# Inverse norms of queries and keys: refined on GpSimd or on VectorE

## What was changed

The Newton step moves from VectorE's list to GpSimd's, between the rotation and the scaling of the tile. It has four linked instructions there instead of three. The written-out orders of steps 16 to 18 are dropped, with all engines' loops running on instead, and some operations of the last steps stand in another order.

```diff
@@ vector engine
-            def inverse_norms(e):
-                if live(e):
-                    need(dve, "a_rsq", e)
-                    for name in ("g_qn0", "g_qn1", "g_kn0", "g_kn1"):
-                        need(dve, name, e - 2)
-                    link(V.tensor_tensor(nq_a, nq_g, nq_y, ALU.mult))
-                    link(V.scalar_tensor_tensor(out=nq_b, in0=nq_a, scalar=-0.5, in1=nq_y, op0=ALU.mult, op1=ALU.mult))
-                    V.scalar_tensor_tensor(out=rk[e % 2], in0=nq_b, scalar=1.5, in1=nq_y, op0=ALU.add, op1=ALU.mult)\
-                        .then_inc(S["v_rs"], 1)
...
-            for n in range(0, 16):
+            for n in range(0, 19):
...
                 scores_below_max(n - 1, 1)
-                if n:
-                    inverse_norms(n)
                 if n:
                     rotary_queries(n, 1)
...
@@ gpsimd engine
+            def link(ins):
+                chained[0] += 1
+                ins.then_inc(g_ch, 1)
+                pool.wait_ge(g_ch, chained[0])
+
+            def inverse_norms(e):
+                if live(e):
+                    need(pool, "a_rsq", e)
+                    link(G.tensor_tensor(nq_a, nq_g, nq_y, ALU.mult))
+                    link(G.tensor_tensor(nq_b, nq_a, nq_y, ALU.mult))
+                    link(G.tensor_scalar(nq_a, nq_b, -0.5, 1.5, ALU.mult, ALU.add))
+                    G.tensor_tensor(rk[e % 2], nq_a, nq_y, ALU.mult).then_inc(S["v_rs"], 1)
...
-            for n in range(0, 17):
+            for n in range(0, 20):
...
                 keys_rotated(n - 1, 0)
                 queries_rotated(n - 1, 0)
+                inverse_norms(n - 1)
                 normed_queries(n - 1, 0)
                 normed_keys(n - 1, 0)
                 probabilities(n - 2, 1)
                 queries_rotated(n - 1, 1)
...
@@ tensor engine, last steps (the orders of the other engines change in the same way)
-            for n in range(0, 16):
+            for n in range(0, 19):
...
-            scores(18, 1)
+            normed_by_channel(17)
             windows(19)
-            normed_by_channel(17)
+            up(17)
+            gate(17)
+            keys_by_channel(19, 0)
+            queries_by_channel(19, 0)
             output(18, 0)
-            gate(17)
-            queries_by_channel(19, 0)
-            up(17)
-            keys_by_channel(19, 0)
```

More of the change, by code:

```diff
@@ L281, in program @@
         s_out = sem("s_out")
-        v_ch = sem("v_ch")
+        v_ch, g_ch = sem("v_ch"), sem("g_ch")
         a_sig, v_silu, t_mod, v_mod = sem("a_sig"), sem("v_silu"), sem("t_mod"), sem("v_mod")
@@ L884, in _ @@
                 down(n - 2, 2)
[L887 to L958, removed]
             probs_by_key(17, 1)
@@ L966, in _ @@
             output(17, 1)
+            probs_by_key(18, 0)
             keys_by_channel(18, 1)
-            probs_by_key(18, 0)
             keys(19, 1)
             ffn_tokens(17)
+            scores(18, 1)
             values(18, 0)
-            scores(18, 1)
+            normed_by_channel(17)
             windows(19)
-            normed_by_channel(17)
+            up(17)
+            gate(17)
+            keys_by_channel(19, 0)
+            queries_by_channel(19, 0)
             output(18, 0)
-            gate(17)
-            queries_by_channel(19, 0)
-            up(17)
-            keys_by_channel(19, 0)
-            down(17, 0)
-            down(17, 1)
             probs_by_key(18, 1)
@@ L984, in _ @@
             values(18, 1)
+            down(17, 0)
+            down(17, 1)
             down(17, 2)
             queries_by_channel(19, 1)
+            keys_by_channel(19, 1)
             output(18, 1)
-            keys_by_channel(19, 1)
             probs_by_key(19, 0)
@@ L993, in _ @@
             normed_by_channel(18)
+            gate(18)
+            probs_by_key(19, 1)
+            up(18)
+            values(19, 1)
             output(19, 0)
[L995 to L998, removed]
             output(19, 1)
+            ffn_tokens(19)
             down(18, 0)
             down(18, 1)
-            ffn_tokens(19)
             down(18, 2)
@@ L1271, in _ @@
                 exp_tables(n - 2)
[L1274 to L1342, removed]
             key_squares(19, 0)
@@ L1348, in _ @@
             queries_kept(18, 1)
+            probs_kept(18, 0)
             keys_kept(18, 1)
-            probs_kept(18, 0)
             key_squares(19, 1)
             variance_root(17)
+            norm_roots(19)
             values_kept(18, 0)
-            norm_roots(19)
             ffn_normed(17)
@@ L1357, in _ @@
             gelu_tables(17)
+            gelu(17, 2)
             gelu(17, 1)
-            gelu(17, 2)
             gelu(17, 0)
@@ L1371, in _ @@
             variance_root(18)
+            exponentials(19, 1)
             values_kept(19, 0)
-            exponentials(19, 1)
             ffn_normed(18)
@@ L1748, in _ @@
             own_masked(1, range(13, 14))
-            inverse_norms(0)
+            rotary_queries(0, 1)
             own_masked(1, range(14, NT))
-            rotary_queries(0, 1)
             rotary_keys(0, 1)
@@ L1792, in _ @@
                 ffn_residual(n - 2)
[L1795 to L1824, removed]
-            attention_residual(15)
@@ L1826, in _ @@
-            query_norms(17, 0)
-            ffn_statistics(15)
-            key_norms(17, 1)
-            query_norms(17, 1)
-            inverse_deviation(15)
-            ffn_normalised(15)
-            guarded_norms(17)
-            score_maxima(16, 1)
-            scores_below_max(16, 1)
-            inverse_norms(17)
-            rotary_keys(17, 1)
-            rotary_queries(17, 1)
-            inverse_sums(16, 1)
-            hidden_gated(15, 1)
-            hidden_gated(15, 0)
-            hidden_gated(15, 2)
@@ L1842, in _ @@
-            ffn_residual(15)
-            score_maxima(17, 0)
-            scores_below_max(17, 0)
-            rotary_keys(18, 0)
-            key_norms(18, 0)
-            inverse_sums(17, 0)
-            rotary_queries(18, 0)
-            query_norms(18, 0)
-            attention_residual(16)
-            query_norms(18, 1)
-            ffn_statistics(16)
-            key_norms(18, 1)
-            inverse_deviation(16)
-            ffn_normalised(16)
-            guarded_norms(18)
-            score_maxima(17, 1)
@@ L1858, in _ @@
-            scores_below_max(17, 1)
-            inverse_norms(18)
-            inverse_sums(17, 1)
-            rotary_queries(18, 1)
-            hidden_gated(16, 0)
-            hidden_gated(16, 1)
-            hidden_gated(16, 2)
-            ffn_residual(16)
-            rotary_keys(18, 1)
             score_maxima(18, 0)
             scores_below_max(18, 0)
+            key_norms(19, 0)
+            inverse_sums(18, 0)
             rotary_keys(19, 0)
-            inverse_sums(18, 0)
-            key_norms(19, 0)
+            query_norms(19, 1)
@@ L1872, in _ @@
             rotary_queries(19, 0)
+            attention_residual(17)
             query_norms(19, 0)
-            attention_residual(17)
-            query_norms(19, 1)
             ffn_statistics(17)
             key_norms(19, 1)
+            guarded_norms(19)
             inverse_deviation(17)
             ffn_normalised(17)
-            guarded_norms(19)
             score_maxima(18, 1)
             scores_below_max(18, 1)
-            inverse_norms(19)
+            rotary_keys(19, 1)
+            inverse_sums(18, 1)
@@ L1884, in _ @@
             rotary_queries(19, 1)
-            inverse_sums(18, 1)
             hidden_gated(17, 0)
+            hidden_gated(17, 2)
             hidden_gated(17, 1)
-            rotary_keys(19, 1)
-            hidden_gated(17, 2)
             score_maxima(19, 0)
@@ L1900, in _ @@
             inverse_sums(19, 1)
-            hidden_gated(18, 2)
+            hidden_gated(18, 1)
             hidden_gated(18, 0)
-            hidden_gated(18, 1)
             attention_residual(19)
             ffn_statistics(19)
+            hidden_gated(18, 2)
             inverse_deviation(19)
@@ L1932, in scaled_tables @@
                         .then_inc(S["g_tab"], 1)
+            chained = [0]
+            def link(ins):
[9 more added lines that the diff above has]
+                    G.tensor_tensor(rk[e % 2], nq_a, nq_y, ALU.mult).then_inc(S["v_rs"], 1)
             def queries_rotated(e, h):
@@ L1989, in _ @@
                 queries_rotated(n - 1, 1)
-            scaled_tables(17)
-            normed_queries(15, 1)
-            keys_rotated(15, 1)
-            normed_keys(15, 1)
-            probabilities(15, 0)
-            keys_rotated(16, 0)
-            queries_rotated(16, 0)
-            normed_queries(16, 0)
-            normed_keys(16, 0)
-            probabilities(15, 1)
-            queries_rotated(16, 1)
-            keys_rotated(16, 1)
-            normed_keys(16, 1)
-            normed_queries(16, 1)
-            probabilities(16, 0)
-            queries_rotated(17, 0)
-            keys_rotated(17, 0)
```

(25 more changed lines are left out.)

## The computation

```python
x = x + ga * attention(h)                       # softmax over the whole matrix
for i in range(6):
    x = attn_layer(shift_tokens(x), Wqkv[i], q_scale[i], k_scale[i], Wo[i]) + x
    x = ffn_layer(shift_tokens(x), ...) + x

def attn_layer(x, Wqkv, qs, ksc, Wo):
    q, k, v = split(x @ Wqkv)
    q = l2norm(q) * qs                          # t / max(norm(t), 1e-12), per head
    k = l2norm(k) * ksc
    q = q * cos * scale + rotate_half(q) * sin * scale
    k = k * cos / scale + rotate_half(k) * sin / scale
    return local_attention(q, k, v) @ Wo        # windows of 32, looking one window back
```

## Baseline

| what | value |
|---|---|
| time, median of 3 runs | 480.37 us (479.44 to 480.5) |
| profiled execution's own time | 482.16 us |
| its span, slowest core (4) | 480.4 us (others 474.9 to 478.9) |
| TensorE matmul busy | 439.9 us, 92% |
| VectorE busy | 363.2 us, 76%, 947 instructions |
| ScalarE busy | 334.6 us, 70% |
| GpSimd busy | 220.5 us, 46%, 218 instructions |
| chain that ended last | PE 48%, issue 16%, DVE 11%, POOL 9% |
| TensorE busy from 430 to 480 us | 43.02 us of 50 |
| TensorE idle for VectorE's L1680 (150 to 480 us) | 5.2 us, 5 times |
| TensorE idle for GpSimd's L1951 and L1968 (same) | 1.6 and 1.1 us |
| GpSimd's L1951 idle for VectorE's L1606 | 76.5 us |

### Its profile

How to read it: one execution, slowest core, us unless ns; L and a number is a source line. 1 busy time by engine, 2 the same in 40 slices (tenths; PEclk the granted TensorE clock), 3 DMA queues, 4 the chain that set the end, 5 groups by cost and what they waited for, 6 DMA issues and landing times.

```text
span 480.4 us, 10895 instructions; the slowest of 8 cores (474.9 to 480.4 us)
## 1 busy us (share of the span) xinstructions
PE 439.9 (92%) x3594; PEld 322.0 (67%) x3594; DVE 363.2 (76%) x947; ACT 334.6 (70%) x620; POOL 220.5 (46%) x218
## 2 busy tenths in 40 slices
PE   3798999977889999798999999999999999999977
PEld 3364557945557777665867867767776776777766
DVE  5826567677678886878988989888887898789734
ACT  1435767555558787575788788778878878877864
POOL 0000002005386584467567567548656657565700
PEclk9998999999789999799999999999999999999999
DMA  6896430000000200010200021002200100000000
GB/s 174 242 272 201 147 134 1 1 1 0 1 0 14 88 3 2 10 39 10 89 1 3 30 47 70 2 1 56 89 2 2 45 1 3 1 1 2 2 1 18
DMA packets 22003, 21.71 MB, mean 45 GB/s; under 512 B 7230, under 2 KB 19132, under 8 KB 21052
## 3 DMA queue, kind: packets, MB, share of 16 engines
q1 hardware_dynamic: 21516, 20.55, 14.3%
q10 hardware_dynamic: 432, 0.46, 0.4%
HBM read 20.80 MB, written 0.20 MB: 44 GB/s over the span
## 4 chain that ended last, share of the span: by engine, by line
PE 48%; issue 16%; DVE 11%; POOL 9%; SPq 5%; ACT 5%; DMA 4%; DVEq 0%; POOLq 0%; ACTq 0%
PE ps L599 10%; PE ps L441 8%; PE ps L531 6%; PE ps L760 5%; PE ps L702 4%; PE ps L738 4%; POOL arena L1938 3%; DMA arena<-const_own_mask 3%; POOL arena L1951 2%; PE ps L517 2%; PE ps L788 2%; POOL arena L1959 2%; SPq L380 2%; PE ps L556 2%; PE ps L549 2%
## 5 line engine op out<-in xcount | busy, mean ns | idle before, releaser
L441 PE MATMUL ps<-ident,arena 128*128 128x128 f32 x479 | 79.4, 289 | 20.6 <-DMA ident<-const_eye 5.8
L441 PEld LDWEIGHTS ps<-ident,arena 128*128 128x128 f32 x479 | 55.9, 145 | 42.8 <-issue 12.5
L599 PE MATMUL ps<-wqk,xa 128*128 128x512 f32 (+1 forms) x156 | 78.9, 634 | 1.2 <-ACT xa L1098 1.2
L760 PE MATMUL ps<-arena,wvo 128*128 128x128 f32 (+1 forms) x608 | 74.4, 276 | 1.3 <-ACT arena L1177 1.3
L760 PEld LDWEIGHTS ps<-arena,wvo 128*128 128x128 f32 x608 | 71.3, 192 | 3.0 <-ACT arena L1177 2.6
L1951 POOL TENSOR_TENSOR arena<-arena,small 128x512 f32<-128x512 f32 x34 | 35.5, 1044 | 76.5 <-DVE small L1606 76.5
L1944 POOL TENSOR_TENSOR arena<-arena 128x512 f32<-128x512 f32 x40 | 50.8, 1271 | 33.8 <-DVE arena L1574 33.8
L1968 POOL TENSOR_TENSOR arena<-arena,small 128x512 f32<-128x512 f32 (+1 forms) x38 | 36.3, 956 | 41.8 <-DVE small L1648 41.2
L1938 POOL TENSOR_TENSOR arena<-arena 128x512 f32<-128x512 f32 x34 | 43.2, 1272 | 5.5 <-DVE arena L1564 5.0
L1959 POOL TENSOR_TENSOR arena<-arena,small 128x512 f32<-128x512 f32 x40 | 41.8, 1044 | 6.0 <-DVE small L1606 5.0
L702 PEld LDWEIGHTS ps<-KT,QTz 128*64 128x64 f32 x1088 | 35.0, 138 | 8.3 <-issue 7.3
(11 more groups left out here) (144 smaller groups left out, 873.1 us busy)
## 6 DMA issues: line engine op xcount, KB each, us to landing
wqk<-in_L_ffn_Wqkv SPq DMA_DIRECT2D x6, 1024.0 KB, 5.8
w1b<-in_L_ffn_W SPq DMA_DIRECT2D x6, 341.0 KB, 3.2
arena<-const_own_mask SPq DMA_DIRECT2D x1, 1216.0 KB, 13.2
arena<-in_L_attn_x SPq DMA_DIRECT2D x4, 256.0 KB, 7.3
KT<-values_by_channel SPq DMA_DIRECT2D x2, 512.0 KB, 9.8
KT<-in_L_ffn_Wo SPq DMA_DIRECT2D x2, 512.0 KB, 11.3
arena<-values_by_channel SPq DMA_DIRECT2D x2, 512.0 KB, 10.6
arena<-in_L_ffn_Wo SPq DMA_DIRECT2D x2, 512.0 KB, 12.0
```

Source lines behind the costliest of these rows:

```text
L441: return nc.tensor.transpose(o, i, ident[0:n, 0:n])
L599: return mm(o, tokens_in(e, 0)[:, c:], wqk[:, w:w + 512], start=True, stop=True)
L760: last = mm(op[:, c:].rearrange("p (w q) -> p w q", q=W), wvo[:, o:o + P], of_head(j), start=(h == FIRST_OUT and j == 0), stop=(h != FIRST ...
```

## Forecast, written ahead of the run

The prediction took TensorE to bound the kernel from 130 us on. From 480.4 us it subtracted 2 us gained and added 0.5 us for the orders, giving 478.9 us, with a range from 475.5 to 482.0 us.

## On the chip

Slower: a run takes 0.71% more time than it did.

The kernel with the change takes 485.0 us (median of 7 runs, 482.23 to 486.69). The kernel before takes 480.9 us over 7 runs of its own. The ratio is 1.0071 with a 95% interval of 1.0041 to 1.0100, so the change makes the kernel slower by 0.7%, or 3.4 us (the medians are 4.1 us apart). The ratio leaves out one of the seven executions before, which took 498.02 us in a slower state of the chip. The profiled execution of the changed kernel is the quickest of its seven (482.23 us, span 480.4 us), which is why its span equals that of before; it is read here by stages and not by its span.

The account below looks back on a forecast made before the run.

Parts of the forecast that it names:

- TensorE bounds the tiles, with 2 us to give back in the dense stretch: From 130 us on TensorE bounds the 20 tiles; it is busy 97.95 of 100 us between 230 and 330 us.
- 12.8 us were counted with the gaps between the linked instructions: VectorE loses three instructions per tile, 0.64 us in the tile read, or 12.8 us over 20 tiles.
- Four chained operations on GpSimd take about 1.2 us, 0.25 us each: GpSimd's added work in each tile: about 0.25 us for 32 columns, 1.2 us with links, 24 us in all.
- The scaling can start about 0.4 us earlier in each tile: From ScalarE's input at 357.64 us, GpSimd's chain ends near 358.9 us; scaling and transposes start about 0.4 us earlier.
- 2 us are gained, mostly before 230 us and in the last tiles: A tenth to a fifth of VectorE's 12.8 us saving reaches TensorE, through L1680 and the gated products: 2 us.
- The dropped orders and the new end may give back 0.5 us: Tiles 16 to 18 taking the loop's order, and the new order at the end, may cost 0.5 us.
- The way to a slower kernel: Chained GpSimd operations cost 0.5 us each, norms come 0.3 us later per tile: about 482.5 us; slower has chance 0.28.

## Looking back

### Why the prediction was wrong

**The main cause of the measured outcome is the new order of the last steps.** The change took 1.0071 (1.0041 to 1.0100) of the time before, and 1.0043 (1.0019 to 1.0066) when measured again. With the orders of the change alone, and the Newton step left on VectorE, the kernel took 1.0043 (1.0017 to 1.0068). With the Newton step on GpSimd alone, and the old orders, it took 1.0007 (0.9980 to 1.0034). The loss lies behind the last tile's inverse root: 38.0 us on the mean of the cores after the change, 36.8 us before, 36.4 us with the step moved and the old order kept. The first two tiles lose another 1.7 us, and that takes up what the moved step gains elsewhere (below).

Without any fall of the clock the end takes 37.7 us with the new order and 36.4 us with the old one, both with the step moved. Of these 1.4 us a run accounts for 0.6 us. VectorE's gated product for the third chunk of tile 18 stands behind the residual and the statistics of tile 19; the down product waits for it, eight filling products (products whose result nobody reads) stand behind the down product, and the transpose that the end depends on waits for them. With that one operation moved back the kernel took 1.0008 (0.9979 to 1.0038), and the end was 0.6 us shorter. What makes up the other 0.8 us was not shown by a run. The traces point to the output products of tile 19: the old order does the first of them in TensorE's wait for ScalarE, the new order does both later, and the transpose ahead of tile 19's statistics begins 27.0 us after the last exponential on the core read, instead of 26.4 us. With the first of them put forward on TensorE alone the kernel took 1.0077 (1.0049 to 1.0105), and TensorE waited 0.93 us there for ScalarE's copy that this product reads, which is also later in the new order.

The rest is the clock. It falls to half between 206 us and the last 5 us of the span on 14 of 40 profiled cores with the new end, and on none of 24 with the old one, and a fall lengthens the end by 1.1 to 1.7 us. Of the 16 falls on these cores 13 come 18.6 to 21.2 us after the last exponential, about where the new order leaves TensorE one transpose of 0.33 us between two waits of 0.77 and 1.37 us (0.77 and 0.93 us with the output product put forward). That the longer idle time brings the falls fits their place, but what decides between one core and the next is open: with the output product put forward TensorE was idle for 8.8 us of the end and 2 of 8 clocks fell, with the orders alone for 8.3 to 8.9 us and 6 of 8 fell.

The prediction's steps, one by one:

- *TensorE bounds the tiles, with 2 us to give back in the dense stretch.* This was right. VectorE's busy time from 230 to 330 us fell by 3.3 us and TensorE's stayed at 97.6 to 98.0 us of 100. VectorE's busy time fell by 10.6 us in all (363.2 to 352.6), where 12.8 us were counted with the gaps between the linked instructions.
- *Four chained operations on GpSimd take about 1.2 us, 0.25 us each.* This was right: 0.25, 0.25, 0.22 and 0.25 us, and 1.24 us with the links. (One of the two rows that the size was read from, 0.73 us for 256 columns, is a product and not an add.)
- *The scaling can start about 0.4 us earlier in each tile.* This step failed. It was read from one tile, in which VectorE came 1.78 us after its input, and there it holds. Over all tiles VectorE's delay was 1.49 us on average against 1.38 us on GpSimd, so the scaling starts 0.1 us earlier and not 0.4. In six of the 20 tiles VectorE was the quicker one, and in the first two it needed only 0.76 and 0.90 us. There the move puts the scaling 0.5 to 0.6 us later, and in tile 1 TensorE waits for it: 1.41 to 1.69 us on the 40 profiled cores with the step on GpSimd, 0.95 to 1.19 us on the 24 with it on VectorE. The waits ahead of the forecast had been read from 150 us on, when these two tiles are over.
- *2 us are gained, mostly before 230 us and in the last tiles.* This step failed. Tiles 0 and 1 became 1.7 us slower, tiles 2 to 14 0.8 us faster. When tiles 0 and 1 alone kept the step on VectorE, the kernel took 0.9963 (0.9937 to 0.9990) of the time before, so a gain of 0.4% exists and the first two tiles give it away. Part of their 1.7 us is the clock: it falls between 128 and 140 us on 36 of the 40 profiled cores whose first tiles have the step on GpSimd, and on 7 of 24 whose first tiles do not. Where it fell alike, by one short fall ahead of 128 us, these tiles took 35.1 us with the step on VectorE (four cores) and 35.9 to 36.1 us with it on GpSimd (four cores), so about 0.8 us are the later scaling itself.
- *The dropped orders and the new end may give back 0.5 us.* This is the mis-sized term that decided the sign. Dropping the orders of steps 16 to 18 cost nothing, but with the step moved the end costs 1.7 us more than in the old order (38.05 against 36.37 us), clock falls included. The prediction did not follow a single operation of the end through the timeline.
- *The way to a slower kernel.* It was named as operations of 0.5 us on GpSimd, giving norms 0.3 us later in every tile. They take 0.25 us; the lateness is there in the first two tiles all the same, as VectorE was quicker in those. The kernel was also slower than the 482.5 us given for that case.

The mean of the cores from tile 0 on rose by 2.2 us, or 0.46% of the kernel's time, in the profiled execution. The measured 0.7% of the seven runs is more. The second measurement, 0.43%, agrees with the sum of the stages; what made up the difference in the first is not settled.

### What to carry to other kernels

Before work is moved to another engine, take the delay from its input to its consumer for every tile, not for one: here VectorE was the later one in 14 of 20 tiles and the quicker one in the first two, where TensorE waited for the difference. A written-out order at the end of a kernel is a change of its own; follow each operation in it to what waits for it, and look for filling products that have become an obstacle. Moving an operation back on one engine does not restore an order that two engines kept together. Test the parts apart, as the sum here hid a gain of 0.4% behind larger losses.

### What the runs showed of the hardware

- An elementwise operation on 128x32 float32 values took 0.25 us on GpSimd (two inputs) and 0.22 us (one input and constants), 0.19 us on VectorE. With a semaphore link to the next operation, GpSimd began one every 0.30 to 0.34 us and VectorE one every 0.23 us.
- TensorE's clock falls in a different place from core to core of one execution. With the new end and the old step, two cores fell twice behind 440 us, four fell once and two did not (the last 5 us left aside). In the five profiled executions with the new end a fall cost the stage 1.1 to 1.7 us. After a wait of 1.68 us on GpSimd's result, which ended at 129.99 us, the mean granted clock on core 7 of the changed kernel was 0.66 between 130 and 135 us:

```profile
130.00:135.00 5.00, 4.90 (x46) 3.67 (x47) 0.96 (x3) 2.44 (x5) 5.00 (x6) 0.66 0.00 0
```

  On core 6 of the kernel before, with a wait of 0.96 us that ended at 131.82 us, it stayed at full rate over the same stretch. One wait does not decide it: on four other cores of the kernel before, with waits of 0.95 to 1.19 us, the clock fell between 128 and 140 us too.

```profile
130.00:135.00 5.00, 3.37 (x29) 2.34 (x30) 3.50 (x10) 2.82 (x6) 4.28 (x5) 1.00 0.00 0
```
